# A graph kernel of four attention layers: order of its tiles, place of its bias adds

## What was changed

The B tiles without in-edges (28) begin among the A tiles that have edges: 20 alternate with them. The tiles without product of B, the last five narrow ones of B and five narrow ones of C stand between the tiles of C; three narrow ones stand ahead of C. A slot of the ring is now the least recently used instead of the next. The bias of the third and fourth layer no longer comes in by VectorE: one more matmul over 128 rows adds it to each half product of B, K and C, from a matrix whose rows 0, 1, 32 and 33 hold the high and low parts of the two biases. The evacuations of K and C move from VectorE to ScalarE. Sums of C with one round need no sum and are read from the ring. The 11 tiles without product stay on chip until D, where the first set of weights was. The dot products of the third and fourth weights with their attention vectors, and the index arithmetic for the third and fourth layer, move into X. What feeds these parts (loading and splitting the biases, shared memory, narrower masks) is left out here.

```diff
+WIDE = (30, 20, 10)
...
     @property
+    def kept(self):
+        return self.kind in "BD" and self.tile < L2
+
...
-    deep = heavy[:5] + [C0] + heavy[5:]
-    order_a = plain[:6] + ones[:8] + [C0] + ones[8:12] + spread_out(spread_out(narrow, heavy), ones[12:] + left) + lone + plain[6:]
-    mixed = spread_out(narrow, deep)
-    order_b = plain[:8] + spread_out(mixed, plain[8:] + ones + lone)
-    tail_b = left
-    order_c = ones[:3] + spread_out(deep, ones[3:]) + narrow
-    order_d = left[:8] + [C0] + left[8:] + spread_out(spread_out(narrow, heavy), ones)
+    edged = spread_out(spread_out(narrow, heavy), ones[12:] + left)
+    free = spread_out(lone, plain[:10]) + plain[10:]
...
+    seq = [Item("X", t, 0) for t in range(NTILE)] + [None] * GAP
+    seq += items("A", wide_at(WIDE[0], free[:6] + spread_out(ones[:12], free[6:])))
+    seq += spread_out(items("A", edged), items("B", free[:20])) + items("B", free[20:])
+    seq += items("B", wide_at(WIDE[1], spread_out(heavy, ones))) + [Item("K", T1, 0)] + items("B", narrow[:3])
+    behind = items("B", narrow[3:]) + spread_out(items("B", left), items("C", narrow[:5]))
+    seq += [None] * GAP + spread_out(items("C", wide_at(WIDE[2], ones[:4] + spread_out(heavy, ones[4:]))), behind) + items("C", narrow[5:])
+    seq += [None] * GAP + items("D", left[:8] + [C0] + left[8:] + spread_out(spread_out(narrow, heavy), ones))
     plan = Net()
-    seq = [Item("X", t, 0) for t in range(NTILE)] + [None] * GAP
-    seq += [Item("A", t, rounds(t)) for t in order_a] + [Item("B", t, rounds(t)) for t in order_b]
-    seq += [Item("K", T1, 0)] + [Item("B", t, rounds(t)) for t in tail_b]
...
-    seq += [None] * GAP + [Item("C", t, rounds(t)) for t in order_c]
-    seq += [None] * GAP + [Item("D", t, rounds(t)) for t in order_d]
...
-    number([it for it in every if it.kind in "XAKC"], "evac_dve")
-    number([it for it in plan.products if it.kind == "B"], "evac_act")
+    number([it for it in every if it.kind in "XA"], "evac_dve")
+    number([it for it in plan.products if it.kind in "BKC"], "evac_act")
...
-            if at + n > SLOTS:
-                at = 0
+            at = min(range(SLOTS - n + 1), key=lambda a: max(used[a:a + n]))
             it.slots = list(range(at, at + n))
+            used[at:at + n] = [plan.at[id(it)]] * n
...
-    w2, w3 = steps_of("X", 16, 3, KT), steps_of("A", 10, 3, KT)
-    v4, w4 = steps_of("A", 58, 1, KT), steps_of("B", 6, 4, KT)
+    def steps(first, by, n=KT):
+        return [first + by * c for c in range(n)]
+
+    w2, u3, v4 = steps(16, 3), steps(36, 2), steps(50, 2)
+    w3 = steps(plan.at[id(plan.of["A"][2])], 2)
+    w4 = steps(plan.at[id(plan.of["A"][-1])] + 8, 3)
...
-    plan.dots3 = {s: c for c, s in enumerate(v4)}
-    plan.second = {s + 1: c for c, s in enumerate(w3)}
-    plan.att = {w2[-1] + 1: 1, w3[-1] + 2: 2, w4[-1] + 2: 3}
-    plan.dots_of_3 = v4[-1]
-
-
-    jobs = [(w2[c], 1, c, c) for c in range(KT)] + [(w3[c], 2, c, 6 + c % 2) for c in range(KT)]
-    jobs += [(v4[c], "v", c, 6 + c % 2) for c in range(KT)] + [(w4[c], 3, c, 6 + c % 2) for c in range(KT)]
+    plan.dots3 = {s + j: (c, j) for c, s in enumerate(u3) for j in range(2)}
+    plan.dots4 = {s: c for c, s in enumerate(v4)}
+    plan.att = {w2[-1] + 1: 1, w3[-1] + 1: 2, w4[-1] + 1: 3}
+    plan.arow_step = {6: 1, u3[0] - 3: 2, v4[0] - 3: 3}
...
+        with ExitStack() as first_set:
+            first_hi = first_set.enter_context(nc.sbuf_tensor("w_hi0", [P, KT, WW], F32R))
+            first_lo = first_set.enter_context(nc.sbuf_tensor("w_lo0", [P, KT, WW], F32R))
+        stay = sb("stay", [P, 2 * KT, WW])
+        w_hi = [first_hi, sb("w_hi1", [P, KT, WW], F32R)]
+        w_lo = [first_lo, sb("w_lo1", [P, KT, WW], F32R)]
...
+        bias_hl = sb("bias_hl", [P, WW], F32R)
+        pick_hl = sb("pick_hl", [P, 2, P], F32R)
...
+        def stays(it):
+
+            return stay[:, it.tile, 0:D]
...
-                if it is not None and it.kind == "B" and not it.plain:
+                if it is not None and it.kind == "B" and not it.plain and not it.kept:
...
-                if it is not None and it.kind == "D":
+                if it is not None and it.kind == "D" and not it.kept:
...
+                    if it.kind == "B" and it.kept:
+                        act.wait_ge(s["prod"], 2 * plan.last_q["B"].no["q"] + 2)
+                    else:
+                        x1_free(it)
+                    to = stays(it) if it.kind == "B" and it.kept else xone[it.buf["x1"]][:, :]
+                    nc.scalar.activation(to, acc[it.buf["agg"]][:, :], ACT.Identity, bias=r[:, 6:7],
...
+                    elif it.softens:
                         act.wait_ge(s["agg"], it.no["agg"] + 1)
                         v = acc[it.buf["agg"]][:, :]
+                    else:
+                        landed(act, it)
+                        v = ring[:, it.slots[0], 0:D]
...
+                biased = it.kind in "BKC" and not it.narrow
...
+                if biased:
+                    if it is first_q["B"]:
+                        pe.wait_ge(s["b_hl"], 1)
+                    ins = nc.tensor.matmul(ps_h[q % 2][:, half, c0:c1], pick_hl[:, 0 if it.kind == "B" else 1, :], bias_hl[:, half * HC + c0:half * HC + c1],
+                                           start=False, stop=True)
...
+                if it.kind == "D" and it.kept:
+                    dve.wait_ge(s["x1"], plan.x1_of[it.tile].no["ln"] + 1)
+                    x = stays(it)
...
-                    if R == 1:
-                        nc.vector.tensor_tensor(o[:, :], row(0), bias[1][:, 0:D], ALU.add).then_inc(s["agg"], 1)
-                        return
                     for r in range(R):
                         v = row(r).rearrange("p (h c) -> p h c", h=8)
                         ins = nc.vector.tensor_tensor(v, v, bcast(a[:, 8 * r:8 * r + 8], 2, D // 8), ALU.mult)
                     link("scaled", ins)
-                    link("acc", nc.vector.tensor_tensor(o[:, :], row(0), bias[1][:, 0:D], ALU.add))
                     for r in range(1, R):
-                        ins = nc.vector.tensor_tensor(o[:, :], o[:, :], row(r), ALU.add)
+                        ins = nc.vector.tensor_tensor(o[:, :], row(0) if r == 1 else o[:, :], row(r), ALU.add)
...
-                if g == at[id(first["A"])] + 12:
+                if g == NTILE - 1:
```

More of the change, by code:

```diff
@@ L74 @@
 NCOL = COL[NR]
+MCOL = tuple(itertools.accumulate([0] + [1 + sum(l <= t < u for l, u in SPANS) for t in range(SPANS[0][1])]))
 NTILE = 79
@@ L124, in softens @@
     @property
+    def kept(self):
+        return self.kind in "BD" and self.tile < L2
+    @property
     def softens(self):
@@ L180, in make_plan @@
     number([it for it in plan.products if it.kind != "X"], "turn", 2)
-    number([it for it in every if it.kind in "XAKC"], "evac_dve")
-    number([it for it in plan.products if it.kind == "B"], "evac_act")
+    number([it for it in every if it.kind in "XA"], "evac_dve")
+    number([it for it in plan.products if it.kind in "BKC"], "evac_act")
     number([it for it in every if it.softens], "soft", 3)
-    number([it for it in every if it.kind in "BCD" or (it.kind == "A" and not it.plain)], "agg", 3)
+    number([it for it in every if it.kind in "BD" or (it.kind == "A" and not it.plain) or (it.kind == "C" and it.softens)], "agg", 3)
     number([it for it in every if it.kind in "BD"], "ln", 4)
     number([it for it in every if it.kind == "B" and it.plain], "pl", 4)
-    number([it for it in every if it.kind in "BKCD"], "x1", 3)
-    number([it for it in every if it.kind in "XBD"], "xr", 3)
+    number([it for it in every if it.kind in "KCD" or (it.kind == "B" and not it.kept)], "x1", 3)
+    number([it for it in every if it.kind in "XB" or (it.kind == "D" and not it.kept)], "xr", 3)
     number([it for it in every if it.kind in "KC"], "elu")
     number([it for it in every if it.kind in "KC" or (it.kind == "B" and it.plain)], "w", 3)
-    last, at, uses, owns = {}, 0, [0] * SLOTS, [0] * SLOTS
+    last, uses, owns, used = {}, [0] * SLOTS, [0] * SLOTS, [-1] * SLOTS
     for it in every:
@@ L221, in make_plan @@
             it.due["stored"] = (b, 16 * stored[b])
-            plan.stored_after[it.kind] = [16 * n for n in stored]
-        if it.kind == "B" and not it.plain:
+            if not it.narrow:
+                plan.stored_after[it.kind] = [16 * n for n in stored]
+        if it.kind == "B" and not it.plain and not it.kept:
             kept[it.buf["x1"]] += 1
@@ L307, in fast_path @@
         hrow = [sb(f"hrow{i}", [P, RW]) for i in range(2)]
-        bias = [sb(f"bias{i}", [P, WW]) for i in range(2)]
+        bias = [sb(f"bias{i}", [P, D + 4]) for i in range(2)]
         watt = [sb(f"watt{i}", [P, KT, 16 if i == 2 else 2]) for i in range(4)]
@@ L442, in slots_free @@
                     eng.wait_ge(s["turned"], p.no["turn"] + 1)
+                elif p.kind == "C" and not p.softens:
+                    eng.wait_ge(s["y"], p.no["elu"] + 1)
```

(85 more changed lines are left out.)

72 lines of the change are left out of this document (35 added, 37 removed).

## The computation

```python
def gat(x, W, a_src, a_dst, b, src, dst):      # second pair's first layer: 8 heads of 96
    h = x @ W
    e = leaky_relu((h @ a_src)[src] + (h @ a_dst)[dst], 0.2)
    w = exp(e - segment_max(e, dst)[dst])
    alpha = w / segment_sum(w, dst)[dst]
    return segment_sum(h[src] * alpha[:, None], dst) + b

own = arange(10000)                              # first pair only: every node is its own neighbour
h = relu(gat(x, W1, ..., b1, [src, own], [dst, own]))
x = layernorm(x + gat(h, W2, ..., b2, [src, own], [dst, own]))
h = elu(gat(x, V1, ..., c1, src, dst))           # 8 heads, no own edge
x = layernorm(x + gat(h, V2, ..., c2, src, dst))
```

## Baseline

| | |
|---|---|
| time, median of 3 (lowest to highest) | 2189.57 us (2188.65 to 2190.4) |
| the profiled execution | 2190.5 us, span 2188.9 us |
| PE, DVE, ACT, POOL busy | 1762.2, 1522.3, 746.5, 868.2 us |
| mean granted TensorE clock | 0.892 |
| DVE busy from 110 to 520 us (X) | 165.00 of 410 us |
| matmuls of the products, L827 | 3 x 2988 |
| HBM traffic | 446.92 MB, mean 204 GB/s |

### One profiled run, no edit

How to read it: one execution, slowest core, us unless ns; L and a number is a source line. 1 busy time by engine, 2 the same in 40 slices (tenths; PEclk the granted TensorE clock), 3 DMA queues, 4 the chain that set the end, 5 groups by cost and what they waited for, 6 DMA issues and landing times.

```text
span 2188.9 us, 29747 instructions
## 1 busy us (share of the span) xinstructions
PE 1762.2 (81%) x10226; PEld 1740.5 (80%) x10226; DVE 1522.3 (70%) x3495; ACT 746.5 (34%) x1920; POOL 868.2 (40%) x845
## 2 busy tenths in 40 slices
PE   5999999999889999999999997997419799850000
PEld 5989999999889999999999997997419799750000
DVE  6854433333469976744378997898898889967996
ACT  1111111111111211111157774666654233344664
POOL 0027677760334433420024444334353323126773
PEclk9999999999999999999999998998668899855555
DMA  4448644443658776763268888898785555339995
GB/s 149 129 108 145 139 128 126 124 130 102 224 175 273 231 224 182 220 200 116 73 184 303 296 300 304 305 318 280 248 291 175 170 170 160 125 124 311 342 356 207
DMA packets 133161, 446.92 MB, mean 204 GB/s; under 512 B 26053, under 2 KB 26070, under 8 KB 133002
## 3 DMA queue, kind: packets, MB, share of 16 engines
q0 software_dynamic: 54944, 231.30, 33.9%
q1 hardware_dynamic: 77050, 210.90, 29.3%
q10 hardware_dynamic: 1008, 2.75, 0.3%
HBM read 299.06 MB, written 145.80 MB: 203 GB/s over the span
## 4 chain that ended last, share of the span: by engine, by line
PE 65%; DVE 21%; ACT 5%; issue 4%; DMA 3%; POOL 1%; DVEq 0%; ACTq 0%; POOLq 0%
PE psum L827 60%; DVE acc L1031 5%; PE psum L804 4%; DVE acc L1029 2%; DVE st L1038 2%; DVE st L1039 1%; DVE ring L1013 1%; DVE t_lo L896 1%; ACT xone L744 1%; POOL ring L568 1%; DVE xone L1057 1%; DVE acc L1017 1%; DVE mv L1041 1%; DVE al L974 1%; ACT rs L708 1%
## 5 line engine op out<-in xcount | busy, mean ns | idle before, releaser
L827 PE MATMUL psum<-w_hi,t_hi 128*128 128x384 f32 (+3 forms) x2988 | 1039.5, 348 | 77.9 <-DVE t_lo L896 43.9
L827 PE MATMUL psum<-w_lo,t_hi 128*128 128x384 f32 (+3 forms) x2988 | 1022.8, 342 | 0.0
L827 PE MATMUL psum<-w_hi,t_lo 128*128 128x384 f32 (+3 forms) x2988 | 1020.0, 341 | 0.0
L827 PEld LDWEIGHTS psum<-w_hi,t_hi 128*128 128x128 f32 x2988 | 580.7, 194 | 83.6 <-DVE t_lo L896 46.4
L827 PEld LDWEIGHTS psum<-w_lo,t_hi 128*128 128x128 f32 x2988 | 581.8, 195 | 0.0
L827 PEld LDWEIGHTS psum<-w_hi,t_lo 128*128 128x128 f32 x2988 | 581.7, 195 | 0.0
L913 DVE TENSOR_TENSOR hrow<-psum,bias 128x384 f32<-128x384 f32 x382 | 211.0, 556 | 438.0 <-PE psum L827 435.2
L657 ACT ACTIVATE t_hi<-psum 128x384 fp32r<-128x384 f32 x356 | 154.8, 487 | 571.8 <-PE psum L827 547.6
L1031 DVE SCALAR_TENSOR_TENSOR acc<-ring,al,acc 128x768 f32<-128x768 f32 x219 | 223.4, 1020 | 7.7
L568 POOL DMA_INDIRECT ring<-h,pairs x180 | 189.2, 1051 | 86.0 <-issue 59.1
L653 ACT CAST t_hi<-xrow 128x768 fp32r<-128x768 f32 x79 | 66.0, 836 | 436.3 <-PE psum L827 436.3
(11 more groups left out here) (181 smaller groups left out, 1778.1 us busy)
## 6 DMA issues: line engine op xcount, KB each, us to landing
h<-hrow SPq DMA_DIRECT2D x190, 385.0 KB, 4.2
ring<-h SPq DMA_DIRECT2D x79, 385.0 KB, 6.3
xrow<-in_xt SPq DMA_DIRECT2D x76, 384.0 KB, 3.8
x<-xone SPq DMA_DIRECT2D x51, 384.0 KB, 5.6
xrow<-x SPq DMA_DIRECT2D x51, 384.0 KB, 6.4
h<-hrow SPq DMA_DIRECT2D x50, 388.0 KB, 5.2
raw<-in_L_gnn_W SPq DMA_DIRECT2D x18, 384.0 KB, 5.7
ring<-h,pairs POOLq DMA_INDIRECT x180, 6.4
```

The costliest lines, as they stand in the source:

```text
L827: ins = nc.tensor.matmul(ps_h[q % 2][:, half, c0:c1], a_[q % 2][:, k, :], b_[i][:, k, half * HC + c0:half * HC + c1], start=start, stop=stop)
```

## Measured

New time over old: 0.9691, so faster.

The changed kernel takes 2121.65 us (median of 4, 2120.32 to 2125.18) against 2189.99 us (median of 4) for the kernel before: the ratio is 0.9691, with a 95% interval of 0.9679 to 0.9703, 3.1% faster. The profiled execution of after has a span of 2123.5 us and a mean granted clock of 0.916.

What follows compares the result with a forecast made beforehand. TensorE was taken to set the pace in full flow, 7.04 us a tile. From 2190 us, 77 less from 1480 to 1960 us, nothing net among the first sums and 12 less in the last stage gave 2100 us, range 2055 to 2145.

Steps and rivals of the forecast that it cites:

- Free tiles mixed in among the first sums: nothing net: From 600 to 1540 us: mixed-in free tiles recover some 20 of 44 idle us of TensorE; 18 go to bias.
- the tail and the filling: From 1480 to 1960 us: 45 us for one remaining filling of the pipeline (six empty steps) and 20 of tail.
- Moving the tail of the second sums between the third sums is worth 77 us: From 1480 to 1960 us: tail and narrow tiles between third sums no longer hold TensorE up; 403 instead of 480 us.
- The relief of VectorE makes room for the tail: VectorE loses bias adds (17.1 and 21.1 us) and 66 half evacuations (35.6 us), room for 11 tiles of some 6 us.
- TensorE pays 29 us for the bias: On TensorE: 166 bias matmuls at 0.177 us each, 29 us; 11 of it counted from 1480 to 1960 us.
- 20 us less for the low clock: From 1480 to 1960 us, mean clock 0.81 before: 20 us taken off the present 347 us of matmuls.
- The dot products moved into the first stage find slack: In the first stage: VectorE has slack for the dot products moved there; no size given.
- 12 us less in the last stage: In the last stage, 228 us with data engines at 0.86: 11 tiles kept on chip spare their loads, 12 us less.
- The way to a slower kernel: Third sums: late gathers of mixed items, second filling, 29 us bias uncovered, only 12 us won; 2207 us; slower given 0.06.

## Review

### Why the prediction was right in direction and range, and which steps failed

**What makes the gain.** The main cause is the order of the tiles. With everything of the change in place except its two reorderings, the kernel took 2200.1 us; with them 2121.65, so they are worth 78.4 us and pay for the 20.2 us that the bias matmuls cost (the kernel without them took 2101.5 us). Within the order the alternation of the second sums' tiles without in-edges with tiles of the first sums is what the rest hangs on: with the alternation alone taken back, the kernel took 2198.5 us, 76.8 more, and was slower than before. The trace shows what it removes. From 560 us, where the first sums begin, to the end of the product of K (the row for nodes without in-edges), the last full one of the second sums, TensorE was idle 79.4 us before, 85.3 with the alternation taken back and 27.1 after; and the same matmuls (5573 and 5571) take 947.7 us with it taken back and 937.9 after, at a granted clock of 0.95 and 0.99. A tile without a product leaves TensorE idle while the other engines do their step. Before, ten of them stood among the last tiles of the second sums, those with most edges; now they stand between products of the first sums. These are the windows of the stretch with the ten tiles, before and after, and of a stretch among the first sums, before and after (length, busy us of PE, PEld, DVE, ACT and POOL, clock, DMA share, GB/s):

```profile
1504.00:1606.00 102.00, 49.69 (x230) 46.23 (x229) 87.00 (x222) 63.88 (x208) 42.27 (x41) 0.72 0.75 256
869.00:1190.00 321.00, 312.37 (x1866) 308.74 (x1866) 271.31 (x675) 145.17 (x401) 122.68 (x123) 1.00 0.73 232
1000.00:1120.00 120.00, 120.00 (x719) 119.43 (x718) 49.11 (x98) 19.07 (x48) 4.77 (x6) 1.00 0.30 97
1000.00:1120.00 120.00, 116.31 (x695) 114.81 (x694) 102.23 (x259) 54.76 (x153) 47.01 (x48) 1.00 0.72 234
```

Around the ten tiles TensorE was idle 52.3 us before and is idle 8.6 us now. The room for them was there: from 1000 to 1120 us VectorE was busy 49 of 120 us before and is busy 102 after, while TensorE still works 116 of the 120. Whether the alternation itself is needed, or whether any place away from those tiles would do, no run shows; nor is the new place of the widest tile, which went back together with the alternation, separated from it.

**"Free tiles mixed in among the first sums: nothing net."** This is the step that failed. It counted 44 idle us of TensorE up to 1540 us, gave back 20 of them and set 18 of bias against these. Up to 1480 us that is what happened: from 560 us TensorE was idle 27.5 us before and is idle 27.1 us after. But the ten tiles without product had left the place behind, where they held TensorE up, and this the step put at nothing: the alternation is worth 35.9 us with the old end of the second sums (2200.1 to 2164.2 us), and 76.8 us with the new one. The prediction put the time behind 1480 us down wholly to the tail and the filling.

**"Moving the tail of the second sums between the third sums is worth 77 us."** Put down to the wrong part, and mis-sized. With that order alone put back the changed kernel took 2164.2 us, so it is worth 42.6 us; without the alternation it is worth 1.6 us (2200.1 to 2198.5), within the spread of these runs. With the alternation the mixing takes away 22 us of idle time up to the end of K's product and 15 us behind it; without, where the ten tiles still hold TensorE up, it adds 2 us ahead and takes 8 us away behind. The stretch as a whole, with the gain of both reorderings in it, came out near the sum: it was put at 403 us from 1480 us on, and the last product ends after 408. Before and after:

```profile
1480.00:1948.00 468.00, 346.29 (x1904) 339.06 (x1902) 401.53 (x902) 205.50 (x498) 150.43 (x140) 0.82 0.59 190
1948.00:2189.00 241.00, 0.51 (x3) 0.43 (x2) 189.41 (x500) 135.87 (x379) 147.59 (x135) 0.50 0.85 299
1480.00:1888.00 408.00, 354.92 (x2052) 346.60 (x2050) 311.77 (x735) 202.78 (x485) 137.84 (x128) 0.90 0.59 196
1888.00:2124.00 236.00, 0.00 (x0) 0.00 (x0) 182.81 (x485) 135.85 (x379) 147.87 (x135) 0.50 0.81 288
```

But the sum set the 403 against 480 us, a window that ends at 1960 us, and the last product before ended at 1948.5 us: the 11.5 us between belong to the wait for the fourth sums, and they stayed. From product to product 61 us went away, not 77. That the 403 itself was met is in part luck: TensorE works 355 us there and not 338, and is idle 53 us and not the 65 of filling and tail.

**"The relief of VectorE makes room for the tail."** Right. With the bias back on VectorE the kernel with the mixed third sums took 2145.5 us, 23.9 more, although TensorE had 166 matmuls less: VectorE was busy 340.5 of 396 us there, against 278.6 of 362, and TensorE idle 83.0 us against 52.8. Where the third sums are not mixed, the relief is a loss: with the alternation and the old end the kernel took 2155.9 us with the bias on VectorE and 2164.2 us with it on TensorE.

**"TensorE pays 29 us for the bias."** Near: without these matmuls the kernel is 20.2 us faster, and in the profiled executions, 25 us apart, the stretch ahead of the third sums is 17 us shorter for 102 of them, nearly the full price, and that behind 8 us for the 64 others, where TensorE also waits. The weight load of these matmuls, 128 rows of which two are not zero, takes 188 ns in the trace, as long as one of the products' in the same window (188 ns). The Trainium skill ("TensorE: Matmul & The Clock Gate", section "LDWEIGHTS (loading the stationary operand)") says that a weight load costs by its columns and not by its rows. No run here shows it: all these loads have 128 rows and 128 columns, so that they take the same time does not test the rows.

**"20 us less for the low clock."** About right: between 560 us and the first gather of the third sums the granted clock rose from 0.94 to 0.99, and in the third sums from 0.86 to 0.89; in the stretch from 1480 us that the term was meant for it rose from 0.82 to 0.90. TensorE is busy only 8.4 us more in all, with 29 us of bias matmuls by their number; so by this estimate some 20 us went elsewhere, by the clock and by the shorter step told of below.

**"The dot products moved into the first stage find slack."** Right: up to 560 us VectorE is busy 295.1 us instead of 250.6, TensorE 522.8 in both. **"12 us less in the last stage."** Mis-sized: counted from the last product it shrank from 240 to 236 us. The data engines' share fell from 0.85 to 0.81 and the time hardly followed; VectorE still works 184 of 236 us there, and what sets the pace of that stage was not tested. The two mis-sized terms, 77 and 12 us, measured 61 and 5, and account for what the sum of 2100 us had too little; 2121.65 us lies in the range all the same.

**The way to a slower kernel** was named as late gathers, a second filling and an uncovered bias, 2207 us. The third sums' mixed items did not hold the kernel up so. A time near 2207 us exists by another way: with the orders put back the kernel took 2200.1 us, with no second filling; there the bias matmuls are paid, and of the rest of the change some 9 us are won (6 of them in the last stage).

### What to carry to other kernels

Where every engine walks one list of items in order, an item that the pacing engine has nothing to do for can cost that engine a whole step. Count such items, and look in the trace for a stretch in which the pacing engine is full and the others are idle: there the ten of this kernel cost 9 us of idle time and not 52. Two reorderings and a shift of work need not add up: test each of them with the others in place and without. Moving the tail was worth 2 us without the alternation and 43 with it. Moving an engine's work away pays only where that engine holds up the pace; elsewhere one pays only for what takes its place. And when a sum compares a stretch with its window before, both must end at the same event, here the last product.

### What was not expected of the hardware

The same 36 matmuls of a tile and its turn take 7.04 us before (6.38 and 0.66) and 6.97 us after (6.31 and 0.66) in the first sums, both at a granted clock of 1.00, the higher of the two levels, 2.4 GHz; the shorter step is there too with the alternation put back, with the old end of the second sums, and with the bias on VectorE. Over the 60 tiles between 700 and 1120 us that is 4 us. The cause was not looked for; all of these kernels share the changed placing of the tensors on chip, but that was not tested by itself. One matmul of 384 or 386 columns with its weight load takes 6.31 / 36 = 175 ns, in a stream of them. The Trainium skill ("TensorE: Matmul & The Clock Gate", section "Back-to-back issue gap") gives N / 2.4 + 2.5 ns for isolated ones, an estimate of 162.5 ns for 384 columns, and says that in a stream this counts too much at large N, with 131 ns measured at 512 columns. The stream here is 13 ns above even the isolated figure; the page and the trace differ, and the measurement decides.
